# The first half of the first two head groups is projected straight into the scores' rows

**Profiler page.** The page is one execution under the profiler, slowest core; times in us unless marked ns, Lnnn a source line. Parts: engine busy times, 40 slices in busy tenths (PEclk is TensorE's granted clock), DMA queues, the critical chain, the costliest instruction groups (busy, mean ns, idle before and its releaser), DMA issues. The chain is left out here.

```text
span 453.3 us, 12389 instructions
## 1 busy us (share of the span) xinstructions
PE 419.5 (93%) x4271; PEld 232.0 (51%) x4271; DVE 360.3 (79%) x821; ACT 355.5 (78%) x566; POOL 149.5 (33%) x163
## 2 busy tenths in 40 slices
PE   8599999999999999999999999997999999599970
PEld 6433434444444445444344444333344898599970
DVE  3458887999998889999987999999688487466760
ACT  2569989899998999989899999996897655366650
POOL 7121000036204013412401332240012576778882
PEclk9969999999999999999999999997999999699995
DMA  3666810639761134545301563555200456466610
GB/s 114 141 186 146 213 40 16 138 77 250 173 144 46 48 88 107 130 111 124 101 2 39 127 152 71 123 143 187 67 13 1 122 155 194 140 188 205 190 48 6
DMA packets 33341, 51.80 MB, mean 114 GB/s; under 512 B 5707, under 2 KB 16497, under 8 KB 33280
## 3 DMA queue, kind: packets, MB, share of 16 engines
q1 hardware_dynamic: 25664, 37.17, 33.2%
q10 hardware_dynamic: 5344, 9.57, 7.4%
q0 software_dynamic: 2272, 4.27, 2.8%
HBM read 20.95 MB, written 5.33 MB: 58 GB/s over the span
## 5 line engine op out<-in xcount | busy, mean ns | idle before, releaser
L997 ACT ACTIVATE prob<-ring 128x1024 f32<-128x1024 f32 x288 | 273.8, 1039 | 29.2 <-PE ring L1175 28.5
L1193 PE MATMUL o_acc<-prob,v_stat 128*32 128x512 f32 (+3 forms) x1536 | 156.3, 502 | 3.3 <-DVE prob L671 2.5
L1175 PE MATMUL ring<-queries,keys 32*128 32x512 f32 (+3 forms) x1536 | 126.9, 386 | 4.9 <-DMA queries<-query_parts 4.1
L1175 PEld LDWEIGHTS ring<-queries,keys 32*128 32x128 f32 x1536 | 70.3, 188 | 76.8 <-issue 45.5
L671 DVE SCALAR_TENSOR_TENSOR prob<-prob,mask_hi 128x1024 f32<-128x1024 f32 (+1 forms) x80 | 81.8, 1023 | 0.0
L657 DVE TENSOR_SCALAR prob<-prob 128x2048 f32<-128x2048 f32 x64 | 77.3, 1219 | 5.5 <-ACT prob L997 5.2
L670 DVE TENSOR_SCALAR prob<-prob 128x1024 f32<-128x1024 f32 (+1 forms) x80 | 64.7, 808 | 14.7 <-ACT prob L997 14.6
L1087 ACT ACTIVATE prob<-ring,b1T 128x128 f32<-128x128 f32 x156 | 44.7, 368 | 32.3 <-PE ring L1295 24.1
L565 POOL DMA_INDIRECT by_expert<-xrow,index x32 | 39.7, 1242 | 78.1 <-DVE index L766 70.9
L1193 PEld LDWEIGHTS o_acc<-prob,v_stat 128*32 128x32 f32 x1536 | 34.1, 109 | 57.7 <-issue 39.8
L555 POOL CAST key_parts<-whole_k 128x512 fp32r<-128x512 f32 x15 | 15.4, 1024 | 103.6 <-ACT whole_k L1019 103.6
(11 more groups left out here) (110 smaller groups left out, 341.9 us busy)
## 6 DMA issues: line engine op xcount, KB each, us to landing
queries<-query_parts SPq DMA_DIRECT2D x62, 256.0 KB, 3.9
v_stat<-in_w ACTq DMA_DIRECT2D x34, 256.0 KB
keys<-key_parts SPq DMA_DIRECT2D x64, 128.0 KB, 2.4
queries<-by_expert SPq DMA_DIRECT2D x39, 66.0 KB, 2.0
xrow<-in_x_rows SPq DMA_DIRECT2D x8, 264.0 KB, 4.5
xT<-in_x_T SPq DMA_DIRECT2D x8, 256.0 KB, 2.8
v_stat<-in_w SPq DMA_DIRECT2D x5, 256.0 KB
out<-prob,queries POOLq DMA_INDIRECT x39, 3.0
```

The lines of the kernel that those rows point to most:

```text
L997: act.activation(prob[u % P_SLOTS][:, 2 * half:2 * half + 2, :].rearrange("p h s -> p (h s)"), slot(("score", u, half))[:], ACT.Exp, scale ...
L1175: last = pe.matmul(out[:, j % 2 * QC + off:j % 2 * QC + off + w], keys[hg][r, kt * P:(kt + 1) * P], queries[hg][r, qc, part, QC - w:QC], s ...
L1193: last = pe.matmul(o_acc[j * VW:(j + 1) * VW, QC - w:QC], v_stat[b % 2][:, hg, kt, j, :], prob[u % P_SLOTS][:, j, off:off + w], start=begi ...
```

**Old kernel.**

| What | Value |
|---|---|
| Time, median of 3 runs | 452.9 us (452.47 to 453.28) |
| Profiled execution | 455.0 us, its span 453.3 us, granted clock 0.963 |
| Busy share: TensorE, VectorE, ScalarE, GpSimd | 93%, 79%, 78%, 33% |
| First scores (unit 0) begin | 17.46 us |
| Unit 2 begins | 23.28 us |
| Unit 5 begins | 32.44 us |
| One ScalarE copy of 128x512 at the start | 0.60 to 0.63 us |
| One VectorE operation on 128x512 at the start | 0.68 to 0.69 us |
| The values of one half taken out by ScalarE | 0.80 to 0.84 us |

**Task.**

```python
def reference(x, ...):                       # x: 4 x 1024 x 128, 16 heads of 8 + 4 columns, latent of 32
    c_q, c_kv = x @ W_DQ, x @ W_DKV
    Q = concat([heads(c_q @ W_UQ), rope(heads(c_q @ W_QR))])
    K = concat([heads(c_kv @ W_UK), broadcast(rope(x @ W_KR))])
    V = heads(c_kv @ W_UV)
    scores = clip(Q @ K.T, -80, 80)
    weights = softmax(where(causal, scores, -inf) / sqrt(12))
    x = layernorm(x + merge(weights @ V) @ W_O)
    y = relu(x @ w1[e] + b1[e]) @ w2[e] + b2[e]     # e: the best of 8 experts, for each token
    return layernorm(x + y)
```

**Patch.** For the first half of batch 0, a job "direct" takes the place of the projection, the split and the transfers of head groups 0 and 1. The weight columns of each group stand twice in a table of their own, so that its projection fills 128 rows, in the order in which the scores read them. ScalarE takes the keys out twice, rounded and times a column of 0 and 1; VectorE joins the two, with a column of 1 and -1, into the keys' rows. VectorE multiplies the queries with a rope table whose rows stand twice, ScalarE (group 0) or GpSimd (group 1) rounds them into the queries' first part, and VectorE subtracts for the second. The projection of the second half and both jobs of the values come after the scores of units 0, 1 and 2, the next pair's projection after unit 4 instead of 3. The new table and the doubled rope rows are loaded where the projection's weights and the first half's rope rows were loaded, and those come later.

```diff
-FIRST_JOBS = [("latent", 0), ("project", 0, 0), ("latent", 1), ("v", 0), ("project", 0, 1)]
-FIRST_STEP_JOBS = {1: ("v", 1), 3: ("project", 1, 0), 8: ("project", 1, 1)}
+FIRST_JOBS = [("latent", 0), ("direct", 0), ("direct", 1), ("latent", 1)]
+FIRST_STEP_JOBS = {0: ("project", 0, 1), 1: ("v", 0), 2: ("v", 1), 4: ("project", 1, 0), 8: ("project", 1, 1)}
...
-    out = [numbered(job, 0) for job in FIRST_JOBS if job[0] == "project"]
+    out = [numbered(job, 0) for job in FIRST_JOBS if job[0] == "direct"]
...
-        w_latent = sb("w_latent", [D, P])
+        w_latent = sb("w_latent", [D, P + 2])
+        odd, sign = w_latent[:, P:P + 1], w_latent[:, P + 1:P + 2]
...
+        rope_first = prob[P_SLOTS - 1][:, 0, :]
+        w_direct = prob[P_SLOTS - 1][:, 1, 0:2 * P].rearrange("p (g c) -> p g c", g=2)
...
+        def landed(b, hg, c):
+            return 64 * sum(not is_direct(i, hg, c) for i in range(b + 1))
...
-            sp.dma_start(w_kq[:], io["w_kq"]).then_inc(w_kq_in, 16)
-            load_rope(0)
+            sp.dma_start(w_direct, io["w_direct"]).then_inc(w_direct_in, 16)
+            for row in range(2):
+                sp.dma_start(rope_first[row:P:2], io["rope_q"][:, half(0)]).then_inc(rope_first_in, 16)
             sp.dma_start(xT[:, half(1)], io["x_T"][0][:, half(1)]).then_inc(xT_in[1], 16)
             sp.dma_start(w_v[:], io["W_UV"]).then_inc(w_v_in, 16)
+            sp.dma_start(w_kq[:], io["w_kq"]).then_inc(w_kq_in, 16)
             load_rope(1)
+            load_rope(0)
...
+            sp.wait_ge(lower_queries, 1)
+            spread_queries(sp, 0, 0, 1)
             sp.wait_ge(lower_keys, 1)
-            spread_keys(sp, 0, 0, 0)
-            sp.wait_ge(lower_queries, 1)
-            sp.wait_ge(kq_in[0][0], 64)
-            spread_keys(sp, 0, 1, 0)
-            spread_queries(sp, 0, 1, 0)
-            spread(0, 0, 1)
+            spread_keys(sp, 0, 0, 1)
+            spread_keys(sp, 0, 1, 1)
+            spread_queries(sp, 0, 1, 1)
             load_xT(1)
             spread(0, 1, 0)
...
-            for first_job in FIRST_JOBS[2:]:
-                if first_job[0] == "project":
-                    upper_of(0, *first_job[1:])
+            pool.wait_ge(direct_whole, 2)
+            pool.tensor_copy(queries[1][:, 0, 0, :], whole_q[1][:]).then_inc(direct_upper, 1)
...
+                else:
+                    dve.wait_ge(direct_queries, i + 1)
                 dve.tensor_tensor(whole_q[i % 2][:], slot(("project", b, pair, c))[:, QC:2 * QC],
                                   rope_q[:, c * QC:(c + 1) * QC], ALU.mult).then_inc(queries_out, 1)
+            def direct(hg):
+                double = slot(("direct", 0, hg))
+                dve.wait_ge(direct_mm, hg + 1)
+                dve.tensor_tensor(whole_q[hg][:], double[:, QC:2 * QC], rope_first, ALU.mult).then_inc(direct_whole, 1)
+                dve.wait_ge(direct_out, hg + 1)
+                dve.scalar_tensor_tensor(out=keys[hg][:, 0:QC], in0=key_parts[hg][:, 0, :], scalar=sign, in1=whole_k[hg][:],
+                                         op0=ALU.mult, op1=ALU.add).then_inc(direct_keys, 1)
+                dve.wait_ge(direct_upper, hg + 1)
+                dve.tensor_tensor(queries[hg][:, 0, 1, :], whole_q[hg][:], queries[hg][:, 0, 0, :], ALU.subtract
+                                  ).then_inc(direct_queries, 1)
...
+            latent_evac(0)
+            dve.wait_ge(rope_first_in, 32)
+            direct(0)
+            latent_evac(1)
+            direct(1)
+            for c in range(NQC):
+                dve.wait_ge(rope_in[c], 32)
...
-                if step_job(u - 1, "project"):
-                    lower_of_keys(*step_job(u - 1, "project")[1:])
-                    lower_of_queries(*step_job(u - 1, "project")[1:])
+                split = 0 if u == 0 else u - 1 if u > 1 else None
+                if split is not None and step_job(split, "project"):
+                    lower_of_keys(*step_job(split, "project")[1:])
+                    lower_of_queries(*step_job(split, "project")[1:])
...
+                else:
+                    act.wait_ge(direct_keys, i + 1)
...
-            for first_job in FIRST_JOBS:
-                if first_job[0] == "project":
-                    keys_evac(0, *first_job[1:])
-                if first_job == FIRST_JOBS[1]:
-                    act.wait_ge(keys_out, 1)
-                    act.activation(key_parts[0][:, 0, :], whole_k[0][:], ACT.Copy).then_inc(upper_keys, 1)
-                    act.wait_ge(queries_out, 1)
-                    act.activation(query_parts[0][:, 0, :], whole_q[0][:], ACT.Copy).then_inc(upper_queries, 1)
-                    act.wait_ge(lower_queries, 1)
-                    spread_queries(act, 0, 0, 0)
-                if first_job[0] == "v":
-                    v_evac(0)
+            for hg in range(2):
+                double = slot(("direct", 0, hg))
+                act.wait_ge(direct_mm, hg + 1)
+                act.activation(key_parts[hg][:, 0, :], double[:, 0:QC], ACT.Copy)
+                act.activation(whole_k[hg][:], double[:, 0:QC], ACT.Copy, scale=odd).then_inc(direct_out, 1)
+                if hg == 0:
+                    act.wait_ge(direct_whole, 1)
+                    act.activation(queries[0][:, 0, 0, :], whole_q[0][:], ACT.Copy).then_inc(direct_upper, 1)
...
+                elif n >= 0 and FILLS[n][0] == "direct":
+                    pe.wait_ge(direct_out, FILLS[n][2] + 1)
+                    pe.wait_ge(direct_whole, FILLS[n][2] + 1)
...
+            def direct(hg):
+                for i in range(2):
+                    r = slice(i * Q0, (i + 1) * Q0)
+                    last = pe.matmul(slot(("direct", 0, hg))[:, i * QC:(i + 1) * QC], w_direct[r, hg, :],
+                                     latent[r, 0:QC], start=True, stop=True)
+                last.then_inc(direct_mm, 1)
...
-                            pe.wait_ge(kq_in[hg][c], (b + 1) * 64)
+                            if is_direct(b, hg, c):
+                                pe.wait_ge(direct_keys, hg + 1)
+                                pe.wait_ge(direct_queries, hg + 1)
+                            else:
+                                pe.wait_ge(kq_in[hg][c], landed(b, hg, c))
...
-            for n, first_job in enumerate(FIRST_JOBS):
-                if n == 1:
-                    pe.wait_ge(w_kq_in, 16)
-                if n == 3:
-                    pe.wait_ge(w_v_in, 16)
-                job(*numbered(first_job, 0))
-                warm(12)
+            latents(0)
+            warm(12)
+            pe.wait_ge(w_direct_in, 16)
+            pe.wait_ge(latent_out, 1)
+            direct(0)
+            direct(1)
+            latents(1)
+            warm(8)
             for u in range(B * UB):
                 score(u)
+                if u == 0:
+                    pe.wait_ge(w_kq_in, 16)
+                    pe.wait_ge(w_v_in, 16)
...
+    out = np.zeros((D, P + 2), np.float32)
+    out[:, P] = np.arange(D) % 2
+    out[:, P + 1] = 1 - 2 * out[:, P]
...
-        "w_latent": latent_weights(a), "w_kq": key_query_weights(a), "W_UV": a["L0_attn_W_UV"],
+        "w_latent": latent_weights(a), "w_kq": key_query_weights(a),
+        "w_direct": np.repeat(key_query_weights(a)[:, 0].reshape(P, 2, QROW), 2, axis=2), "W_UV": a["L0_attn_W_UV"],
```

More of the change, by code:

```diff
@@ L97, in numbered @@
         return kind, sums(b, *which)
-    return (kind, b, *which) if kind == "project" else (kind, b * NQC + which[0])
+    return (kind, b, *which) if kind in ("project", "direct") else (kind, b * NQC + which[0])
 def job_at(b, n):
@@ L153 @@
 PROJECT_NO = {project: i for i, project in enumerate(PROJECTS)}
-MISC_JOBS = [job for job in MISC_JOBS if job[0] != "project"]
+MISC_JOBS = [job for job in MISC_JOBS if job[0] not in ("project", "direct")]
 MISC_NO = {job: i for i, job in enumerate(MISC_JOBS)}
 def fills():
-    out = [numbered(job, 0) for job in FIRST_JOBS if job[0] == "project"]
+    out = [numbered(job, 0) for job in FIRST_JOBS if job[0] == "direct"]
     for u in range(B * UB):
@@ L319, in build @@
         upper_queries, lower_queries = sem("upper_queries"), sem("lower_queries")
+        w_direct_in, rope_first_in = sem("w_direct_in"), sem("rope_first_in")
+        direct_mm, direct_out, direct_whole = sem("direct_mm"), sem("direct_out"), sem("direct_whole")
+        direct_upper, direct_keys, direct_queries = sem("direct_upper"), sem("direct_keys"), sem("direct_queries")
         v_mm, v_out = sem("v_mm"), sem("v_out")
@@ L387, in pad, with is_direct @@
                 eng.dma_start(by_expert[bass.ds(at, P), :], pad_row[:]).then_inc(padded, 16)
+        def is_direct(b, hg, c):
+            return ("direct", hg) in FIRST_JOBS and b == 0 and c == 0
+        def landed(b, hg, c):
+            return 64 * sum(not is_direct(i, hg, c) for i in range(b + 1))
         def rows_of_group(hg):
@@ L411, in parts_spread @@
                 for hg in (2 * pair, 2 * pair + 1):
```

(8 more changed lines are left out.)

**Effect.** The edit saved 1.6% of the run time.

The changed kernel takes 445.57 us (median, 444.52 to 446.76) against 452.69 us for the kernel before in the same comparison: a ratio of 0.9835, 95% interval 0.9811 to 0.9860, or 7.1 us less. Its profiled execution took 446.76 us, with a span of 445.0 us.

A forecast was written before the change was run, and what follows sets the result against it. Transfers and ScalarE were taken to bound the start, TensorE the steady stretch after it. Unit 5 starting 7.5 us earlier, less 1 us for slack and clock, gave about 6.6 us gain: 446.3 us, range 444.3 to 449.5.

The forecast's parts named there:

- The steady stretch carries the gain to the end: After 33.4 us TensorE is busy for 26.41 of 26.60 us, so time saved at the start should last to the end.
- The first scores 5.6 us earlier: Unit 0 at the start: after projection, ScalarE copies and VectorE operations, first score at about 11.9 us instead of 17.46.
- The second group's parts split in time for unit 2: Second head group at the start: its parts should be split by about 14.5 us, before unit 2 wants them.
- ScalarE's ten exponentials and four evacuations put unit 5 at about 25 us: Units 0 to 4: exponentials of 0.94 us, evacuations of about 0.6 and 0.8 us; unit 5 begins 7.5 us earlier.
- 1 us taken off for the clock and late transfers: Start up to unit 5: 1 us deducted for unit 5's small slack and some low-clock work, leaving about 6.6 us gain.
- Almost no slack for the second half's transfers: Ahead of unit 5: second half's split ends at about 18.3 us, its transfers land at about 24, almost no slack.
- the rival that the prediction feared most: Second half's transfers, issued late behind moved weights, hold unit 5 past 33 us at half clock: about 454 us.

**Why the prediction was right.**

The prediction was 446.3 us (444.3 to 449.5), faster with a chance of 0.93; measured were 445.57 us and a ratio of 0.9835 (0.9811 to 0.9860). The main cause is the one it named. Before the change, the first scores (unit 0) and those of the second head group (unit 2) waited for the transfers that spread the split parts over the scores' rows; the change writes the parts there directly. With transfers of the same bytes put back into the changed kernel for both groups, the ratio to the kernel before went from 0.9835 to 0.9945: about two thirds of the gain was lost. Counted from the first projection, unit 6, behind which TensorE stays full, moved back by 4.68 of the 6.32 us that the change gains there.

The new order of the jobs belongs to this cause. Alone, in the kernel before, it gave a ratio of 1.0023 and no gain. But before the change TensorE had other work until 16.10 us (the values, the second half's projection and idle-time matmuls), and waited only 1.36 us for the transfers ahead of unit 0 at 17.46. By these rows unit 0 could move to 11.08 us because the transfers went and because this work moved behind it. The direct writing in the old order was not run, so the two shares are not parted.

What the put-back transfers did not restore, 1.64 us of position, stays open. They differ from those of before in three ways: they read every second of 128 rows and land faster (2.4 us for the queries, against 4.4 and 3.5 for the two groups before), the first group's queries come from another queue, and the second group's transfers do not wait for the first group's to land. No run tried transfers in the old form on the new order.

Step by step:

- **The steady stretch carries the gain to the end: right.** From 33.4 to 60 us TensorE was busy for 26.41 of 26.60 us before, and is for 26.60 after. Unit 6 starts 6.32 us earlier counted from the first projection, and the kernel takes 7.1 us less; in the other kernels the two gains differ by up to 0.9 us as well, in either direction. That unit 6's bare positions differ by 7.03 us, almost the kernel's 7.1, is partly chance: 0.71 us of that is the first projection's own start.
- **The first scores 5.6 us earlier: right.** They start 6.38 us earlier in the profiles (17.46 to 11.08), but 0.71 us of that is the first projection's own start (7.91 and 7.20), which scatters between 6.43 and 7.91 us in eight profiles. From the projection on it is 5.67 us. The operations that the forecast names end at 11.6 us at the latest; the rest up to its 11.9 had no named source.
- **The second group's parts split in time for unit 2: right.** They were put at 14.5 us; VectorE ends at 13.98 us and unit 2 starts at 14.85 with no wait for them.
- **ScalarE's ten exponentials and four evacuations put unit 5 at about 25 us: about right in place, but not for that reason.** Unit 5, the first that needs the second half, starts at 25.55 us. ScalarE is not busy throughout: it waits 1.29 and 1.06 us for scores, since TensorE works at a granted clock of 0.50 from about 17.5 to 24.3 us. Before this stretch TensorE waited 0.88 us for the values' buffer. With that gap filled by idle-time matmuls the clock stayed at 1.00, ScalarE worked from 12.26 us to 24.02 us almost without a pause, and unit 5 started at 24.21 us: there the forecast reason holds. The named ScalarE times add up to 12.2 us behind 11.9, which is 24.1; the last 0.9 us to 25 had no named source.
- **1 us taken off for the clock and late transfers: too small.** The half clock holds units 5 and 6 by about 1.76 us of position: with the gap filled unit 6 came that much sooner, counted from the first projection. Part of the close hit on unit 5 is therefore luck. From the first projection it was put at 17.1 us, plus the 1 us; it came after 16.60 us without the half clock and 18.35 with it, so a path 0.5 us too long and a clock term 0.75 us too small nearly cancel. The kernel's time does not show the 1.76 us: the ratio with the gap filled is 0.9830 (0.9808 to 0.9853). The slow stretch has become shorter (6.8 us instead of 10.2), but is still there.
- **Almost no slack for the second half's transfers: right, but hidden.** They are issued from 18.00 us on (their split was put at 18.3), and unit 5 does not wait for them at half clock. With the clock kept up it waited 0.33 us for the keys. So the rival that the prediction feared most, transfers that hold unit 5 past 33 us and a kernel of about 454 us, was far off.

The prediction did not say how the two waits add up, and they don't. With the first group's transfers alone put back the kernel took 449.46 us, with the second group's alone 448.81, with both 449.19 (the kernel before: 451.76 on that chip); unit 6 came 4.55, 3.60 and 4.68 us later than in the changed kernel, from the first projection. A wait ahead of unit 0 gives the second group's transfers the time to land, so either one restores most of what both restore, and both had to go. Nor was the lost clock the real prize: the old kernel with its two waits filled by idle-time matmuls was at half clock for 3.4 us instead of 10.2, and took 452.52 against 452.85 us.

**What to carry to other kernels.**

When the start of a kernel holds two waits in a row, removing one may buy little: the other wait takes its place, so look at both before the sum is made. A wait can also be longer than the idle time that the profile shows: here 1.36 us of idle time stood behind work that could be done later, and with that work moved away the same transfers left TensorE idle for 5.35 us. Follow the gain to the first point after which the bounding engine stays full (here unit 6), and count from a common event near the start, since the first projection's start scatters by more than a microsecond between profiles. A transfer that only rearranges rows in the chip's own memory can be replaced by a matmul with doubled columns. Here each group got a projection of its own (about 1 us) and its own six copies and splits, where six had served both groups; that took the place of transfers for which TensorE, with no other work, waited 3.40 to 5.35 us.

**What was not expected of the hardware.**

**Transfers that read every second row moved data twice as fast.** In the kernel before they read 64 neighbouring rows: the DMA engines were busy for 88% of the time from 12.5 to 16.5 us and moved 184 GB/s, mostly the first group's queries from ScalarE's queue; from 18.9 to 20.0 us, with the second group's transfers from SyncE's queue, it was 90% and 203 GB/s. Put back into the changed kernel, from SyncE's queue and reading every second of 128 rows, they moved 386 GB/s at 96% (12.6 to 14.0 us). The rows written were every second of 128 in all of them, and the queue does not make the difference. The Trainium skill, on the page "SBUF — State Buffer", section "Door 1: The DMA port swizzle", says that rows 0 to 63 reach only 8 of the memory's 16 ports, which rows of both halves together reach in full. The trace agrees with it: 184 against 386 GB/s. The time to landing does not follow from the rate alone: with the second group's transfers put back alone, its queries landed 3.8 us after their issue and not 2.4, though the DMA engines moved 372 GB/s from 16.3 to 17.0 us; from 15.6 to 16.3 us they were nearly idle (6%), and no run shows why.

**A short gap came before a long slow stretch.** A wait of 0.88 us ahead of 17.02 us, in a stretch (12 to 17.5 us) in which TensorE was busy for only 4.24 of 5.50 us, was followed by half clock (1.2 instead of 2.4 GHz) until about 24.3 us, though TensorE was busy throughout from 17.5 us. The Trainium skill, on the page "TensorE: Matmul & The Clock Gate", section "Part 1: The HAM clock gate", puts it thus: "the default state is throttled, and activity releases the throttle." The trace agrees in that more activity kept the clock up: with 14 idle-time matmuls in the gap the granted clock from 17.5 to 23.3 us was 1.00 instead of 0.50. Once at half clock, TensorE was busy for about 6.8 us before the clock rose again.
